# Opening of a cross attention: three stores of a key in a row, then its stackings

## The edit

For batches 0 and 1 SyncE's queue is put into another order. The stores of the three thirds are issued one behind the other, each when its parts are split; the stackings of the three thirds follow, each when its store has landed. For batch 0 the stores also move ahead of the wait for the last value product of the self-attention (`attn_pv`) and of the transfer of the row of ones into `KS[0]`; the stackings stay behind both. For batch 1 the stores stay behind the wait for `attn_proj` and the row of ones. No transfer is added or left out, and the loop for the other batches is as it was.

```diff
--- before.py
+++ after.py
@@ -361,9 +361,6 @@
                 .then_inc(load_ones, 16)
             for u in (0, 1):
                 sp.dma_start(CX[u], ctx_t[u, :, :]).then_inc((cross_ctx0, cross_ctx1)[u], 16)
-            sp.wait_ge(attn_pv, PAIRS)
-            sp.wait_ge(load_ones, 16)
-            sp.dma_start(KS[0][SHIFT:SHIFT + 1], ones_scratch).then_inc(load_ones, 16)
             outs, ins_ = (cross_out0, cross_out1, cross_out2), (cross_in0, cross_in1, cross_in2)
 
             def load_ctx(b, u):
@@ -396,12 +393,17 @@
 
             for n in range(THIRDS):
                 store_third(0, 0, n)
+            sp.wait_ge(attn_pv, PAIRS)
+            sp.wait_ge(load_ones, 16)
+            sp.dma_start(KS[0][SHIFT:SHIFT + 1], ones_scratch).then_inc(load_ones, 16)
+            for n in range(THIRDS):
                 stack_third(0, 0, n, True)
             sp.wait_ge(attn_proj, PAIRS)
             sp.wait_ge(load_ones, 32)
             sp.dma_start(KS[1][SHIFT:SHIFT + 1], ones_scratch).then_inc(load_ones, 16)
             for n in range(THIRDS):
                 store_third(1, 1, n)
+            for n in range(THIRDS):
                 stack_third(1, 1, n, True)
 
             def cross(b, u, more=True):
```

## The computation

```python
x = x + _L0_attn_ref(_layernorm(x), ...)
x = x + _L0_xattn_ref(_layernorm(x), ctx_1024, ctx_1024, W_q, b_q, W_k, b_k, W_v, b_v, W_o, b_o)

def _L0_xattn_ref(Q, K, V, ...):
    q = _split_heads(Q @ W_q.T + b_q)
    k = _split_heads(K @ W_k.T + b_k)
    v = _split_heads(V @ W_v.T + b_v)
    scores = einsum('bhqd,bhkd->bhqk', q, k) / sqrt(8)
    probs = softmax(scores, axis=-1)
    ctx = einsum('bhqk,bhkd->bhqd', probs, v)
    ...
    return ctx @ W_o.T + b_o
```

## The kernel as it stood

| | before |
|---|---|
| time, median of 3 runs | 963.22 us (963.04 to 965.76) |
| profiled execution: its time, its span | 961.76 us, 960.0 us |
| TensorE busy | 818.9 us (85%) |
| VectorE busy | 546.9 us (57%) |
| ScalarE busy | 486.8 us (51%) |
| GpSimd busy | 263.6 us (27%) |
| mean granted TensorE clock | 0.936 of full speed |
| chain that ended last | TensorE 46%, DMA 19%, of which the stores k_parts<-FW 10% |

### Its profile

How to read it: one execution, slowest core, us unless ns; L and a number is a source line. 1 busy time by engine, 2 the same in 40 slices (tenths; PEclk the granted TensorE clock), 3 DMA queues, 4 the chain that set the end, 5 groups by cost and what they waited for, 6 DMA issues and landing times.

```text
span 960.0 us, 26159 instructions
## 1 busy us (share of the span) xinstructions
PE 818.9 (85%) x10336; PEld 641.8 (67%) x10336; DVE 546.9 (57%) x1206; ACT 486.8 (51%) x732; POOL 263.6 (27%) x232
## 2 busy tenths in 40 slices
PE   6988764789999999999999989888787498866998
PEld 4877654266667676666777767776566487764687
DVE  1455181855666666666666633666577955435545
ACT  3474663276677676776767656444342232320332
POOL 3032233323333333333333200110332544520000
PEclk9999987689999999999999989999799799976999
DMA  7000007767788888888888735200001112200000
GB/s 240 2 1 0 0 16 132 138 181 137 158 174 174 169 171 174 176 176 176 172 168 173 139 93 182 61 0 1 23 1 45 55 79 89 90 22 0 2 1 19
DMA packets 74300, 91.49 MB, mean 95 GB/s; under 512 B 5500, under 2 KB 65924, under 8 KB 74244
## 3 DMA queue, kind: packets, MB, share of 16 engines
q1 hardware_dynamic: 74246, 90.73, 40.6%
HBM read 63.41 MB, written 18.91 MB: 86 GB/s over the span
## 4 chain that ended last, share of the span: by engine, by line
PE 46%; DMA 19%; issue 11%; DVE 7%; POOL 7%; ACT 6%; SPq 3%; POOLq 0%; ACTq 0%; DVEq 0%
PE ps L243 43%; DMA k_parts<-FW 10%; DMA arena<-k_parts 7%; SPq L392 3%; PE ps L467 3%; ACT arena L997 2%; POOL FW L316 1%; POOL FW L321 1%; POOL QS L1365 1%; ACT FW L1045 1%; ACT QS L1015 1%; POOL FW L319 1%; DMA arena<-in_ctx_t 1%; DMA X<-in_x 1%; POOL rstd L301 1%
## 5 line engine op out<-in xcount | busy, mean ns | idle before, releaser
L1406 DVE TENSOR_REDUCE arena<-ps 112x1 f32<-112x500 f32 x384 | 243.1, 674 | 161.0 <-PE ps L243 159.6
L243 PE MATMUL ps<-arena 125*32 125x112 f32 (+9 forms) x5744 | 307.3, 269 | 27.5 <-POOL arena L1358 11.0
L243 PEld LDWEIGHTS ps<-arena 125*32 125x32 f32 (+5 forms) x5744 | 239.0, 134 | 86.9 <-issue 71.0
L1122 ACT ACTIVATE arena<-ps 125x896 f32<-125x896 f32 x192 | 174.2, 917 | 79.0 <-PE ps L243 78.2
L243 PE MATMUL ps<-arena,QS 56*64 56x65 f32 (+2 forms) x1344 | 181.5, 294 | 31.8 <-DMA arena<-k_parts 10.6
L997 ACT ACTIVATE arena<-ps 125x512 f32<-125x512 f32 (+8 forms) x141 | 100.9, 727 | 170.5 <-PE ps L243 112.4
L243 PEld LDWEIGHTS ps<-QS,arena 97*125 97x125 bf16 x1536 | 110.8, 140 | 41.7 <-issue 39.7
L243 PEld LDWEIGHTS ps<-arena,QS 56*64 56x64 f32 (+3 forms) x1344 | 94.0, 156 | 59.0 <-issue 33.8
L243 PE MATMUL ps<-QS,arena 97*125 (+1 forms) x1536 | 126.0, 226 | 0.7 <-ACT QS L997 0.7
L316 POOL TENSOR_TENSOR FW<-FW 128x500 f32<-128x500 f32 x45 | 51.2, 1137 | 234.6 <-ACT FW L1045 234.6
L467 PE MATMUL ps<-CT,arena 128*128 128x128 f32 x312 | 45.7, 290 | 33.5 <-DVE arena L295 8.2
(11 more groups left out here) (156 smaller groups left out, 818.4 us busy)
## 6 DMA issues: line engine op xcount, KB each, us to landing
k_parts<-FW SPq DMA_DIRECT2D x48, 375.0 KB, 4.9
arena<-k_parts SPq DMA_DIRECT2D x48, 375.0 KB, 5.1
arena<-in_ctx_t SPq DMA_DIRECT2D x16, 750.0 KB, 5.3
arena<-k_parts SPq DMA_DIRECT2D x48, 250.0 KB, 5.6
QS<-arena SPq DMA_DIRECT2D x32, 256.0 KB, 2.4
arena<-k_parts SPq DMA_DIRECT2D x48, 125.0 KB, 5.8
arena<-in_l_w SPq DMA_DIRECT2D x1, 2048.0 KB, 12.2
FW<-in_f_w SPq DMA_DIRECT2D x1, 1024.0 KB
```

The source lines that it names most:

```text
L243: return nc.tensor.matmul(o, lhsT, rhs, start=start, stop=stop, **kw)
L1122: nc.scalar.activation(PX[kt % 3][0:KN].rearrange("p (a h) q -> p a (h q)", a=2), ps[0:KN, 2 * (kt % 2):2 * (kt % 2) + 2, 0:4 * XQ], ACT.E ...
L1406: nc.vector.tensor_reduce(MX[0:XQ, q % XG, q // XG:q // XG + 1], ps[0:XQ, 5 - q % 2 if opening else 5 + q % 2, 0:KC], AX.X, ALU.max)\
```

## Measured

Run time went down by 1.6%.

The kernel took 947.86 us (median of 4 runs, 946.48 to 948.87) against 963.86 us before (963.04 to 965.76, 4 runs): a ratio of 0.9836 with a 95% interval of 0.9815 to 0.9856, 16.0 us or 1.6% faster. In a second measurement, beside the kernel before on one chip, it took 946.17 us against 959.14, a ratio of 0.9851 (0.9819 to 0.9882), 13.0 us. (Gains in us are differences of the two medians; a ratio comes with the runs and need not be the quotient of the medians. By its ratio the second gain would be 14.3 us.) The profiled execution took 947.3 us, its span is 945.5 us. The prediction gave 950.8 us, range 947.0 to 956.0.

The account below looks back on a forecast made before the run. The prediction took the order of SyncE's queue to bound the opening of cross attention. 10.3 us at XNT plus 2.05 us of context wait made 12.4 us; 963.2 less that gave 950.8 us, range 947.0 to 956.0.

Parts of the forecast that it names:

- main term: Opening of cross attention: token copy XNT, freed from the last store of batch 0, starts at 153.8, 10.3 us earlier.
- What follows moves through whole: From XNT to the first scores TensorE and VectorE run on each other, so the 10.3 us pass on undiminished.
- The context wait: Opening, TensorE: key 1's stackings and the context load behind them end earlier, so its wait of 2.05 us goes.
- The sum: Whole kernel: 10.3 us at XNT plus 2.05 us of context wait gives 12.4 us gained.
- The steady loop keeps its length: Steady loop: starts 12.4 us earlier and keeps its period, with no wait seen on anything that keeps its old time.
- The way to the other side: Opening: overlapping stores and stackings delay first scores; XNT starts at 167, not 164.14, about 966 us; unlikely, chance of slower 0.03.

## Review

### Why the prediction was right

The main cause of the measured outcome: before the change SyncE did not issue a store until the stackings of the store before were issued, and each of those waited for a landing. The last store of batch 0 landed about 162.5 us into the span; ScalarE, which needed that store's buffer for its next copy, stood still for it and held the token copy (its copy XNT of the normalized and transposed tokens) behind it until 164.14. With the three stores issued in a row, ahead of the wait for the last value product, that copy started at 152.31, and 10.45 of the 12.3 us by which the opening became shorter lie there. (The opening is taken here from the token copy of the pair before, which the change does not touch, to SyncE's first store of batch 2: 86.29 us before, 73.95 after.) With the stores of batch 0 alone in a row the kernel took 949.88 us against 960.63 us of the kernel before in the same measurement; with those of batch 1 alone 960.06 us, no difference. With both batches in a row but the stores of batch 0 still behind that wait it took 948.92 us; in its trace the opening was 8.8 us shorter, so the row is most of the gain and the place ahead of the wait the rest.

- **The size of the main term.** The prediction took the copy to be bound by the normalized tokens once the store was out of the way, and put 10.3 us on it. The trace shows 10.45 us: the normalization ended at 151.89, the transposes began at 151.94, the copy at 152.31. Two small errors cancel in the agreement: counted from the token copy of the pair before, the tokens were ready 0.24 us later than the prediction assumed, and the copy began 0.42 us behind them instead of the 0.74 us or so it allowed, since it follows the first of the two transposes. The Trainium skill's page "DMA: Bandwidth & Descriptors" (Anatomy of one DMA — SWDGE (gpsimd) path) says that a wait on a semaphore is made by the issuing sequencer ahead of dispatch and never by the DMA engines. The section is on transfers that GpSimd issues; this sentence of it speaks of the DMA engines in general. The trace of SyncE's queue agrees: VectorE had split the second third by 139.10 us in the kernel before (the line below ends there), and its store was issued at 147.53, when the queue's own waits let it.

```profile
...
138.42 0.68 DVE L321 TENSOR_TENSOR FW<-FW 128x500 bf16<-128x500 f32 x1
...
```

- **What follows moves through whole.** The prediction let the gain at the token copy pass undiminished to the steady loop. It did, and 1.9 us came on top, which the prediction did not have: the 16 products behind the token copy took 1.99 us at a granted clock of 1.00, where they had taken 3.73 us at 0.50. Before, the clock had fallen to 0.50 by the end of a 4.95 us idle gap of TensorE ahead of the first scores, and was still there when the products came; after, the gaps were 2.10 and 0.26 us and the clock stayed at 1.00. With the stores of batch 0 in a row but behind the wait for the last value product, a gap of 2.92 us stood ahead of the first scores, the clock was 0.50 behind it and the products took 3.73 us again.
- **The context wait, mis-sized.** The prediction added 2.05 us for TensorE's wait for the context load. The wait went, as it said, but it was worth nothing: ScalarE's eight stack copies of 4.57 us ended only 0.30 us ahead of the copy that needed the projected context, with the wait and without it. This is the term of the sum that failed: it measured nothing. With the stores of batch 1 alone in a row the wait was gone and the first store of batch 2 came 39.37 us behind the token copy, as before. After the change the same copies hold the same place:

```profile
...
180.37 4.57 ACT L1017 ACTIVATE QS<-arena,CT 96x448 bf16<-96x448 f32 x8
185.24 0.68 ACT L1046 ACTIVATE FW<-ps,PC 128x500 bf16<-128x500 f32 x1 [0.30 <-ACT QS L1017]
...
```

- **The sum.** 12.4 us was forecast and the opening became 12.3 us shorter, but the agreement is luck in part: a term of 2.05 us that was worth nothing stands for one of 1.9 us that was not seen. The second measurement, 946.17 us, lies under the lower end of the range of 947.0 us; the kernel before was 4.7 us quicker beside it, and the gain it shows, 13.0 us, is the nearer one to the 12.4 us.
- **The steady loop keeps its length.** Right: from the first store of batch 2 to the end 756.5 us before, 755.7 after.
- **The remainder.** 16.0 us were measured first and 13.0 us in a second measurement. In the two traces 1.4 us of the difference lie in self-attention, ahead of everything that the change touches; there the granted clock of the stretch from 50 to 80 us was 0.94 in one execution and 1.00 in the other, which need not be the whole of it. Before, then after:

```profile
...
core 0: us, PE busy (x) PEld busy (x) DVE busy (x) ACT busy (x) POOL busy (x), PEclk, DMA share, GB/s
...
50.00:80.00 30.00, 24.86 (x403) 23.14 (x403) 13.23 (x20) 18.88 (x25) 8.73 (x5) 0.94 0.00 0
...
```

```profile
...
core 0: us, PE busy (x) PEld busy (x) DVE busy (x) ACT busy (x) POOL busy (x), PEclk, DMA share, GB/s
...
50.00:80.00 30.00, 24.86 (x406) 22.03 (x406) 14.13 (x25) 19.34 (x25) 8.84 (x6) 1.00 0.00 0
...
```

  Such scatter is wide in this case: over its eight traces, whatever SyncE's order, the time up to the token copy of the pair before ran from 114.2 to 117.2 us and the time from the first store of batch 2 to the end from 752.2 to 756.5 us, and the kernel before has the longest of both. Whether the rest of the 16.0 us over the 12.3 is scatter of this kind or a small gain elsewhere stays open; the intervals of both measurements (13.9 to 17.8 and 11.3 to 17.4 us) allow a microsecond or two of it.
- **The way to the other side.** The prediction named one way to lose: stores and stackings slow each other, the stacked keys come late, and the first scores, which stand ahead of the transposes on TensorE, hold them back. The nine stackings issued in a row did slow one another: they took 5.5 us (the first) to 11.7 us (the ninth) to land, where the first three of the kernel before took 5.3 to 6.0. But the three that the first scores need had landed by about 148.6 us; the scores started at 149.25 without a wait and the tokens were ready at 151.89. It is a real path nonetheless: with the stores left behind the wait for the last value product the first stackings went out about 4 us later, the first scores came at 152.83 and the token copy went 1.7 us later. The margin of the change is those few microseconds.

### What to carry to other kernels

In a queue that both issues transfers and waits for their landings, put every issue that is ready ahead of the first wait; look for the engine that waits for the buffer at the far end of such a queue, since the cost shows there and not on the queue. The Trainium skill's page "DMA: Bandwidth & Descriptors", Rules for kernel authors, advises to issue a DMA early and to wait on its semaphore late. The 10.45 us of this case agree. Before adding up waits on a path, check what else ends at the same place: a wait of 2.05 us on TensorE was worth nothing because ScalarE was busy until 0.30 us before its result was used. And where two paths end close together both must be freed: the token copy 6.7 us earlier on its own, by a change of ScalarE's order, brought the steady loop forward by 0.6 us, because the context load was still at the end of the same queue.

### What the runs showed of the hardware

The clock that TensorE was granted differed behind idle gaps that differ little. With the whole change TensorE was idle for 2.10 us, ran two transposes, was idle for 0.26 us more, and the 16 products ran at 2.4 GHz in 1.99 us. With the stores of batch 0 behind the wait for the last value product it was idle for 2.92 us; the granted clock was 0.86 on average over that gap and 0.50 behind it, so two scores, two transposes and the 16 products ran at 1.2 GHz, the products in 3.73 us, although only 0.15 us of idle time stood directly ahead of them. With ScalarE's order alone changed the products took 3.73 us as well, 0.92 us of idle time directly ahead of them and 4.83 us ahead of the scores before. So the gap to look at can lie one step further back than the slow products. Nor does a gap's length alone say when the clock falls: it averaged 0.86 over those 2.92 us and 0.99 over the 4.95 us ahead of the first scores in the kernel before. A change that only moves waits can so gain or lose 1.7 us on products that it does not touch. The second point is scatter: the kernel before had medians of 963.86, 960.63 and 959.14 us in three measurements, so gains of this size are to be compared only with the kernel before in the same measurement.
